# A transformer block on eight cores: first loads on two queues, router tables in PSUM, three low parts of weights by VectorE, extra matmuls early on

## What was changed

The qkv weights are loaded in two halves on two queues (SyncE's and ScalarE's), and the smaller tables follow on ScalarE's. The bias comes as one row and is spread over the partitions by a matmul with ones. The context is split by GpSimd behind its attention work, and not by ScalarE at the head of its list. PE runs small products of ones (one row by 128x128) into a bank that nothing reads yet: 6, then 3 ahead of the projections, 8 behind them. PE turns the k stack when only that is ready. The tables of the router (prob, key, above, count) lie in PSUM, so that each operation on 64 columns in that chain has an operand there; the gate product of tile 1 moves into the chain. The low parts of weight tiles 0, 1 and 2 are made by VectorE, those of 0 and 1 between the moments and the use of the square root that GpSimd computes.

```diff
     def sync(sp):
         sp.dma_start(xT[:], ...).then_inc(x_loaded, 16)
-        sp.dma_start(w_qkv[:], ...).then_inc(x_loaded, 16)
-        sp.dma_start(b_qkv[:], a["b_qkv"].to_broadcast([P, QKV])).then_inc(tables_loaded, 16)
-        sp.dma_start(rope[:], a["rope"]).then_inc(tables_loaded, 16)
-        sp.dma_start(ident[:], a["ident"]).then_inc(masks_loaded, 16)
-        sp.dma_start(gmask[:], a["gmask"]).then_inc(masks_loaded, 16)
+        sp.dma_start(w_qkv[:, 1, :], a["w_qkvT"][P:2 * P, :]).then_inc(x_loaded, 16)
+        sp.wait_ge(x_loaded, 48)
...
+        def load_tables():
+            act.dma_start(w_qkv[:, 0, :], a["w_qkvT"][0:P, :]).then_inc(x_loaded, 16)
+            act.dma_start(b_row[:], a["b_qkv"]).then_inc(row_loaded, 16)
+            act.dma_start(rope[:], a["rope"]).then_inc(tables_loaded, 16)
+            act.dma_start(ident[:], a["ident"]).then_inc(masks_loaded, 16)
+            act.dma_start(gmask[:], a["gmask"]).then_inc(masks_loaded, 16)
...
         def first():
-            meanwhile(act)          # ScalarE: split_context
+            load_tables()
             stack_q()
...
+        meanwhile(pool)             # GpSimd: split_context, after turn(1)
         pool.wait_ge(rest_loaded, 48)
...
+        def keep_busy(times):
+            for _ in range(times):
+                pe.matmul(bank_s[1][:, 0:P], ones[:], ones[:], start=True, stop=True)
+
+        def spread_bias():
+            pe.wait_ge(ones_set, 1)
+            keep_busy(6)
+            pe.wait_ge(row_loaded, 16)
+            pe.matmul(bank_y[:, 0:QKV], ones[:], b_row[:], start=True, stop=True).then_inc(bias_spread, 1)
...
-            if r == 0:
+            if r == 0 and b == 0:
+                pe.wait_ge(k_stacked, 1)
+            elif r == 0 or (r == 1 and b == 0):
                 pe.wait_ge(stacked, b + 1)
...
-        pe.wait_ge(x_loaded, 32)
+        spread_bias()
+        keep_busy(3)
+        pe.wait_ge(x_loaded, 48)
         for b in range(NB):
             project(b)
+        keep_busy(8)
         pe.wait_ge(masks_loaded, 32)
...
+    route_psum = {n: banks[2][:, NT + i * NB * NE:NT + (i + 1) * NB * NE].rearrange("p (b e) -> p b e", b=NB)
+                  for i, n in enumerate(("prob", "key", "above", "count"))}
...
-        split_low(0)                # GpSimd
-        norm.root(pool, 0, FIRST)
-        for t in range(1, AHEAD):
-            split_low(t)
-        for b in range(1, NB):
+        for b in range(NB):
             norm.root(pool, b, FIRST + b)
         for t in range(AHEAD, TILES):
             split_low(t)
...
         norm.moments(dve, stats, b)
+        first_low(dve, b)
         norm.apply(dve, x, x, b, FIRST + b).then_inc(x_normed, 1)
+
+    def first_low(dve, t):
+        dve.wait_ge(w_high, t + 1)
+        dve.tensor_tensor(w_l[t][:], e.raw[t][:], w_h[t][:].bitcast(F32), ALU.subtract).then_inc(w_first, 1)
...
-            link(dve.scalar_tensor_tensor(out=equal[:], in0=count[:], scalar=float(TOP), in1=equal[:], op0=ALU.is_le, op1=ALU.mult))
+            link(dve.scalar_tensor_tensor(out=equal[:], in0=count, scalar=float(TOP), in1=equal[:], op0=ALU.is_le, op1=ALU.mult))
             gate(0)
-            link(dve.tensor_tensor(above[:], above[:], equal[:], ALU.add))
-            link(dve.tensor_tensor(prob[:], prob[:], above[:], ALU.mult))
-            link(dve.tensor_reduce(rowsum[:], prob[:], AX_X, ALU.add))
+            link(dve.tensor_tensor(picked[:], above, equal[:], ALU.add))
+            link(dve.tensor_tensor(prob, prob, picked[:], ALU.mult))
+            link(dve.tensor_reduce(rowsum[:], prob, AX_X, ALU.add))
             link(dve.reciprocal(rowsum[:], rowsum[:]))
+            gate(1)
...
             enter_norm(dve, b)
+            if b == NB - 1:
+                for t in range(NB, AHEAD):
+                    first_low(dve, t)
             enter_low(dve, b)
         route()
...
         for t in range(STEPS):
-            if early[t] and t >= 1:
+            if early[t] and t >= 2:
                 gate(t)
```

More of the change, by code:

```diff
@@ L104, in _ @@
         def _(pool):
-            A.gpsimd(pool)
+            A.gpsimd(pool, L.split_context)
             B.load_first(pool)
@@ L114, in _ @@
         def _(act):
-            end_a = A.scalar(act, L.split_context, lambda act: B.split_pair(act, 0))
+            end_a = A.scalar(act, lambda act: B.split_pair(act, 0))
             L.affine(act, 0)
@@ L196, in stage_a @@
     b_qkv, b_o = sb("b_qkv", [P, QKV], F32), sb("b_o", [P, D], F32)
+    ones, b_row = sb("ones", [1, P], F32), sb("b_row", [1, QKV], F32)
     rope, gmask = sb("rope", [P, 2, HD], F32), sb("gmask", [STACK, HALF], F32)
@@ L211, in stage_a @@
     x_loaded, tables_loaded, masks_loaded, rest_loaded = (sem("a_" + n) for n in ("x_loaded", "tables_loaded", "masks_loaded", "rest_loaded"))
+    ones_set, row_loaded, bias_spread, k_stacked = (sem("a_" + n) for n in ("ones_set", "row_loaded", "bias_spread", "k_stacked"))
     zeroed, biased, qkv_ready, qkv_used = sem("a_zeroed"), sem("a_biased"), sem("qkv_ready"), sem("qkv_used")
@@ L226, in sync @@
         sp.dma_start(xT[:], a["xT"].rearrange("(c p) t -> p c t", p=P)).then_inc(x_loaded, 16)
-        sp.dma_start(w_qkv[:], a["w_qkvT"].rearrange("(c p) n -> p c n", p=P)).then_inc(x_loaded, 16)
-        sp.dma_start(b_qkv[:], a["b_qkv"].to_broadcast([P, QKV])).then_inc(tables_loaded, 16)
-        sp.dma_start(rope[:], a["rope"]).then_inc(tables_loaded, 16)
-        sp.dma_start(ident[:], a["ident"]).then_inc(masks_loaded, 16)
-        sp.dma_start(gmask[:], a["gmask"]).then_inc(masks_loaded, 16)
+        sp.dma_start(w_qkv[:, 1, :], a["w_qkvT"][P:2 * P, :]).then_inc(x_loaded, 16)
+        sp.wait_ge(x_loaded, 48)
         sp.dma_start(w_o[:], a["w_oT"].rearrange("(c p) n -> p c n", p=P)).then_inc(rest_loaded, 16)
@@ L237, in stage_a, with scalar @@
     rot_k = rot[:, D:HEADS * HD].rearrange("p (h c) -> p h c", h=2)
-    def scalar(act, meanwhile, at_end):
+    def scalar(act, at_end):
+        def load_tables():
[4 more added lines that the diff above has]
+            act.dma_start(gmask[:], a["gmask"]).then_inc(masks_loaded, 16)
         def stack_q():
@@ L311, in scalar, with gpsimd @@
         return end
-    def gpsimd(pool):
+    def gpsimd(pool, meanwhile):
         for i in range(2):
@@ L357, in turn @@
             pool.tensor_tensor(k_stack[:, :, 1, :], rot_k, k_stack[:, :, 0, :].bitcast(F32), ALU.subtract).then_inc(stacked, 1)
-        pool.wait_ge(tables_loaded, 32)
+        pool.wait_ge(tables_loaded, 16)
         for b in range(NB):
@@ L389, in turn_first @@
             link(dve.tensor_copy(k_stack[:, :, 2, :], rot_k))
-            dve.tensor_tensor(k_stack[:, :, 1, :], rot_k, k_stack[:, :, 0, :].bitcast(F32), ALU.subtract)
+            dve.tensor_tensor(k_stack[:, :, 1, :], rot_k, k_stack[:, :, 0, :].bitcast(F32), ALU.subtract).then_inc(k_stacked, 1)
             dve.wait_ge(stack_high, 1)
@@ L433, in first @@
         def first():
-            dve.wait_ge(tables_loaded, 32)
-            link(dve.tensor_scalar(b_qkv[:, 0:D], b_qkv[:, 0:D], float(HD) ** -0.5, None, ALU.mult))
+            dve.memset(ones[:], 1.0).then_inc(ones_set, 1)
+            dve.wait_ge(bias_spread, 1)
+            dve.tensor_scalar(b_qkv[:, 0:D], bank_y[:, 0:D], float(HD) ** -0.5, None, ALU.mult)
+            link(dve.tensor_copy(b_qkv[:, D:QKV], bank_y[:, D:QKV]))
             bias(0)
+            dve.wait_ge(tables_loaded, 16)
             turn_first()
@@ L659, in sync, with split_context @@
             sp.dma_start(e.wc_raw[gp % 2][:], a["wc_pairs"][gp]).then_inc(wc_loaded[gp % 2], 16)
-    def split_context(act):
-        act.wait_ge(ctx_loaded, 16)
-        act.activation(e.c_h[:], e.ctxT[:], ACT.Copy).then_inc(c_high, 1)
+    def split_context(pool):
+        pool.wait_ge(ctx_loaded, 16)
+        pool.tensor_copy(e.c_h[:], e.ctxT[:]).then_inc(c_high, 1)
     def set_up(dve):
@@ L1190, in late_buffers @@
     e.cwT = sb("cwT", [P, NT], F32R)
-    names = ("logit", "prob", "key", "above", "equal", "count")
+    names = ("logit", "equal", "picked")
     e.small = {n: sb("r_" + n, [P, NB, NE], F32) for n in names}
@@ L1194, in late_buffers @@
     e.negmax, e.rowsum, e.nabove = (sb("r_" + n, [P, NB], F32) for n in ("negmax", "rowsum", "nabove"))
-    e.cw_high, e.cw_stack = sb("cw_high", [P, NB, 2, NE], F32R), sb("cw_stack", [P, NB, 2, 2, NE], F32)
+    e.cw_stack = sb("cw_stack", [P, NB, 2, 2, NE], F32)
     return e
@@ L1214, in stage_c @@
     cwT_ready, cwT_kept = sem("cwT_ready"), sem("cwT_kept")
+    w_first = sem("e_w_first")
     w_high, w_ready, tile_done, sum_ready = sem("e_w_high"), sem("e_w_ready"), sem("e_tile_done"), sem("e_sum_ready")
@@ L1219, in stage_c, with w_split @@
     own = lambda b: slice(b * T, (b + 1) * T)
+    route_psum = {n: banks[2][:, NT + i * NB * NE:NT + (i + 1) * NB * NE].rearrange("p (b e) -> p b e", b=NB)
+                  for i, n in enumerate(("prob", "key", "above", "count"))}
     FIRST = 2 * NB
+    def w_split(eng, t):
```

(44 more changed lines are left out.)

## The program it belongs to

```python
# per core: 2 batches x 128 tokens, 256 features
x = layernorm(x + attention(x))             # 32 query heads, 8 key heads, head size 8, rotary tables
x = layernorm(x + cross_attention(x, ctx))  # own and context keys, inputs rounded to 8 bits
x = layernorm(x + ffn(x))

def ffn(x):
    logits = x @ gate_w.T                        # 32 experts
    rw, scores = softmax(logits), sigmoid(logits)
    sel = top_k(scores, 4)                       # on equal scores the lower index first
    w = rw[sel] / rw[sel].sum()
    a_e = silu(x @ Wg_e) * (x @ Wu_e) * w_e      # every expert; the others have w_e = 0
    return sum_e a_e @ Wd_e + 0.05 * (the same with 16 small experts)
```

## Baseline

| | before |
|---|---|
| time, median of 3 | 309.94 us (309.78 to 310.19) |
| the profiled execution: its time, and the span of its slowest core | 310.08 us, 308.2 us |
| spans of the 8 cores | 305.3 to 308.2 us |
| PE busy, PEld busy | 241.9 us (78%), 207.1 us (67%) |
| DVE, ACT, POOL busy | 211.2, 182.0, 160.4 us |
| the chain that ended last, by engine | PE 43%, DVE 30%, ACT 10%, POOL 8% |
| granted TensorE clock (share of full speed) at 8 to 16, 16 to 20, 20 to 30 us | 0.95, 0.50, 0.56 |
| the same at 195 to 206, 206 to 214, 214 to 250 us | 0.64, 0.73, 0.97 |
| PE busy of the 36 us from 214 to 250 us | 34.27 us |

### One profiled run, no edit

How to read it: one execution, slowest core, us unless ns; L and a number is a source line. 1 busy time by engine, 2 the same in 40 slices (tenths; PEclk the granted TensorE clock), 3 DMA queues, 4 the chain that set the end, 5 groups by cost and what they waited for, 6 DMA issues and landing times.

```text
span 308.2 us, 4908 instructions; the slowest of 8 cores (305.3 to 308.2 us)
## 1 busy us (share of the span) xinstructions
PE 241.9 (78%) x1550; PEld 207.1 (67%) x1550; DVE 211.2 (69%) x597; ACT 182.0 (59%) x506; POOL 160.4 (52%) x180
## 2 busy tenths in 40 slices
PE   2578988564789879879896724675988999999992
PEld 1257555252677758759685612575988999999991
DVE  0457886799657889898898888395455555555554
ACT  1158886245778778977779641163656566565630
POOL 3181001438446594864646135163777587888822
PEclk9956999859599999999999985586999999999998
DMA  7816300209770509413004002114354366662001
GB/s 112 212 56 206 69 1 0 68 6 267 221 263 1 204 5 338 157 51 69 2 0 68 3 25 77 53 58 116 125 163 125 97 195 187 172 180 75 0 0 35
DMA packets 11273, 31.31 MB, mean 102 GB/s; under 512 B 2544, under 2 KB 4464, under 8 KB 10608
## 3 DMA queue, kind: packets, MB, share of 16 engines
q1 hardware_dynamic: 9952, 20.00, 22.9%
q0 software_dynamic: 1296, 11.01, 12.0%
HBM read 32.84 MB, written 0.26 MB: 107 GB/s over the span
## 4 chain that ended last, share of the span: by engine, by line
PE 43%; DVE 30%; ACT 10%; POOL 8%; issue 4%; DMA 3%; SPq 1%; POOLq 0%; DVEq 0%; ACTq 0%
PE bank L1456 6%; PE bank L1458 6%; PE bank L1457 6%; ACT sb_probs L258 3%; PE bank L1473 3%; POOL sb_b_probs L821 3%; PE bank L1475 3%; PE bank L1474 3%; DVE sb_b_st L932 3%; DVE sb_b_magic L613 3%; DMA sb_ctxT<-ctxT 3%; PE bank L1095 3%; ACT sb_b_probs L892 2%; PE bank L1110 2%; PE bank L1465 2%
## 5 line engine op out<-in xcount | busy, mean ns | idle before, releaser
L1254 POOL TENSOR_TENSOR sb_e_wl<-sb_e_raw,sb_e_wh 128x768 fp32r<-128x768 f32 x40 | 74.3, 1861 | 33.1 <-ACT sb_e_wh L1274 33.1
L1456 PE MATMUL bank<-sb_x_h,sb_e_wh 128*128 128x256 f32 x160 | 46.8, 292 | 4.6 <-DVE sb_e_gated L1350 4.6
L1457 PE MATMUL bank<-sb_x_h,sb_e_wl 128*128 128x256 f32 x160 | 46.3, 289 | 0.0
L1458 PE MATMUL bank<-sb_x_l,sb_e_wh 128*128 128x256 f32 x160 | 46.1, 288 | 0.0
L1312 ACT ACTIVATE sb_e_hid_h<-bank 128x256 fp32r<-128x256 f32 x40 | 15.4, 385 | 34.3 <-DVE bank L1398 32.0
L1456 PEld LDWEIGHTS bank<-sb_x_h,sb_e_wh 128*128 128x128 f32 x160 | 31.7, 198 | 5.0 <-DVE sb_e_gated L1350 5.0
L1274 ACT ACTIVATE sb_e_wh<-sb_e_raw 128x768 fp32r<-128x768 f32 x40 | 33.7, 845 | 0.0
L1457 PEld LDWEIGHTS bank<-sb_x_h,sb_e_wl 128*128 128x128 f32 x160 | 31.7, 198 | 0.0
L1458 PEld LDWEIGHTS bank<-sb_x_l,sb_e_wh 128*128 128x128 f32 x160 | 31.7, 198 | 0.0
L821 POOL TENSOR_TENSOR sb_b_probs<-sb_b_probs,sb_b_precip 128x512 f32<-128x512 f32 x16 | 19.7, 1230 | 20.5 <-DVE sb_b_precip L955 20.5
L1400 DVE TENSOR_TENSOR sb_e_hid_l<-bank,sb_e_hid_h 128x256 fp32r<-128x256 f32 x40 | 17.0, 425 | 19.5 <-ACT sb_e_hid_h L1312 19.5
(11 more groups left out here) (189 smaller groups left out, 675.4 us busy)
## 6 DMA issues: line engine op xcount, KB each, us to landing
sb_e_raw<-w_tiles SPq DMA_DIRECT2D x40, 384.0 KB, 3.8
sb_w<-w_pairs POOLq DMA_DIRECT2D x4, 1536.0 KB, 8.0
sb_sel<-sel POOLq DMA_DIRECT2D x1, 2560.0 KB, 10.8
sb_wc_raw<-wc_pairs SPq DMA_DIRECT2D x4, 512.0 KB, 4.8
sb_wp<-wproj_pairs POOLq DMA_DIRECT2D x4, 512.0 KB, 7.7
sb_w_qkv<-w_qkvT SPq DMA_DIRECT2D x1, 384.0 KB, 4.9
sb_xT<-xT SPq DMA_DIRECT2D x1, 256.0 KB, 3.0
sb_w_o<-w_oT SPq DMA_DIRECT2D x1, 256.0 KB, 7.4
```

Of the source, the lines that this page charges most:

```text
L1254: pool.tensor_tensor(w_l[k][:], e.raw[t % RAWS][:], w_h[k][:].bitcast(F32), ALU.subtract).then_inc(w_ready, 1)
L1456: pe.matmul(bank[:, 0:NT], w_h[k][:, col], e.x_h[:, c, :], start=(c == 0), stop=False)
L1457: pe.matmul(bank[:, 0:NT], w_l[k][:, col], e.x_h[:, c, :], start=False, stop=False)
L1458: mm = pe.matmul(bank[:, 0:NT], w_h[k][:, col], e.x_l[:, c, :], start=False, stop=(c == KC - 1))
```

## Timing with the edit

Faster: a run takes 3.1% less time than it did.

The changed kernel takes 300.31 us (median of 4 runs, 299.87 to 300.76), against 310.02 us of the kernel before in the same runs (309.78 to 310.19). The ratio is 0.9687, with a 95% interval of 0.9669 to 0.9706: 3.1% faster, 9.7 us, inside the forecast range of 292.0 to 302.5 and 3.3 us above the forecast.

What follows compares the result with a forecast made beforehand. PE was taken to wait on serial chains at stage A's head and stage C's entry, and to be the limit itself from 214 us. 309.9 - 5 - 8.5 is 296.4 us, taken as 297.0; range 292.0 to 302.5.

Steps and rivals of the forecast that it cites:

- stage A: Head of the kernel: stacks ready earlier without the context, 3.3 us, plus PE at full clock, 2 us; about 5 us.
- stage C: Its entry and router: VectorE operations no longer held beside GpSimd and a low clock avoided; about 8.5 us saved.
- the low clock: Before the experts: PE's low clock of 206 to 214 us avoided, within the 8.5 us; no separate size stated.
- The entry of stage C: Before the logits: three held VectorE operations freed, 4.6 us, counted as 3.8 because PE is busy; 0.8 given back.
- The give-back: Before the logits: VectorE's three low parts may hold GpSimd's tiny steps for the square root, costing 0.8 us.
- The router: Three operations of 1.4 to 1.9 us fall to about 0.2, saving 4.5 us; PE last; first weighting near 205.
- full clock for the scores: Head of the kernel: about 6 us of chained PE work at clock 0.5 to 0.56, kept at full clock, 2 us less.

Runs made afterwards that it cites:

- the stage C part alone: Kernel before plus low parts of tiles 0 to 2 on VectorE, router tables in PSUM and earlier gate product; head-of-kernel changes left out: 301.09 us.
- the stage A part alone: Kernel before plus loads on two queues, bias by matmul, context split by GpSimd and all 17 small products; no low-part or router-table changes: 308.93 us.
- the three experiments on stage A: Changed kernel without all 17 small products, 297.90 us; without only the 8 behind the projections, 299.18 us; the stage A part alone, 308.93 us.

## Afterwards

### Why the prediction was right about the total and wrong about stage A

The forecast was 297 us: 5 us from the head of stage A, 8.5 us from stage C. The kernel takes 300.31 us. Stage C was right; stage A was sized nearly four times too large (5 us said, 1.3 measured with its part of the change alone).

**The main cause.** The gain is made in stage C, by VectorE operations that no longer wait for GpSimd. With the stage C part alone the kernel took 301.1 us (9.4 us less than before), with the stage A part alone 308.9 (1.3 less). In the kernel before, six operations of VectorE with every operand in SBUF met one of GpSimd's low parts (1.8 to 1.9 us each; a low part is what the rounded high part of a weight tile leaves) and took 1.4 to 2.0 us in place of 0.2 to 0.4: three at the entry of stage C and three in the router. With the four router tables put back into SBUF, and nothing else, those in the router were back at 1.92, 1.44 and 1.84 us and the kernel took 304.9 us, 5.6 less than before in place of 9.7. With the three low parts put back on GpSimd those at the entry were back at 1.80, 1.94 and 1.96 us and the kernel took 302.7, 7.7 less than before. These two account for 4.1 and 2.0 us by these gains, 4.6 and 2.4 by the medians of the kernels, and in the mean of the eight cores of the profiles for 4.5 and 3.2. The remaining 1.3 to 3.3 us of stage C were not taken apart; in them are the earlier gate product of tile 1 (before, ScalarE and TensorE waited for it until 210.8 us) and the low clock that TensorE had until after 214 us (0.65 granted from 213 to 218 us). The Trainium skill says in GPSIMD Engine Reference, Key points, that GpSimd shares its SBUF interfaces with VectorE and contends with VectorE instructions that have two SBUF inputs or run in a 2-port mode. With that rule the runs agree for the router: its held operations have two SBUF inputs of 64 columns, and with one input in PSUM they take 0.22 us in the midst of five low parts. Two of those held at the entry have only one tensor as input, in SBUF; whether they run in such a mode is not to be seen in the profile.

**The entry of stage C: right.** Said: 4.6 us of holding, 0.8 of it hidden behind the last product of batch 0, 0.8 given back because VectorE's new low parts hold GpSimd's small steps; net 3.0. Measured between the traces: 3.1, and 3.2 in the mean of the eight cores. The give-back was seen: GpSimd's addition for the square root grew from 0.23 to 0.84 us beside VectorE's low part of 0.93. Behind the moments of batch 0 this was hidden as the last product ran, behind those of batch 1 it was on the chain.

**The router: right.** Said: three operations fall from 1.4 to 1.9 us to 0.2, 4.5 us in all, TensorE's early tiles come to be last, first weighting near 205 us. Measured: 0.22, 0.22 and 0.23 us (4.5 in all), TensorE's early tiles done at 202.84 us and VectorE's chain at 202.29, and 204.3. Of the 9.1 us by which that came earlier 0.8 had been gained upstream, so 8.3 are stage C's own, and 8.4 were said. The term was a little low in all: 8.5 said, 9.2 between the traces (10.0 less 0.8), 9.4 with the stage C part alone. Beside the held operations (3.0 and 4.5 us) the forecast left 1.0 us for the low clock; the traces have 1.6 beside them, 0.7 ahead of the first weighting and 0.9 behind it. Behind it 1.0 us was lost again when only the tables went back to SBUF, so most of that 0.9 hangs on the router too.

**Stage A: the step that failed.** Said: weights and tables come a little earlier, the stacks are ready near 11.3 us, the eight products behind the projections end near 12.3, and full clock for the scores gives 2 us; 5 in all. The context's load did leave the chain as said. But:

- The start of the projections was later, not earlier: 7.3 us in the mean of the cores against 5.8. Ahead of them TensorE now waits for the bias row, spreads it (1.6 us) and runs products of ones. The loads in two queues had landed a little earlier: SyncE's next load, which waits for them, was issued at 5.7 us in the mean (5.3 without the products), where the projections before began at 5.8. But TensorE couldn't use that: even without the products the projections began at 6.1 us, on every core 1.5 us after the start of the bias row's matmul. The Trainium skill says in Trainium Kernel Development and Optimization, Key Constraints, that transfers issued from several queues share the same 16 DMA engines and that this saves only the issue time. With that this trace agrees: the first half of the weights was issued at 0.73 us, not 1.22, and the gain at the landing was no more than that.
- The small products stand in TensorE's list in front of work that is ready. The k stack was ready at 13.35 us and turned at 14.72. Without the eight behind the projections the kernel took 299.2 us, without all 17 it took 297.9: they cost 2.4 to 2.9 us together, about half of it each group. The forecast counted 1.0 us for the eight (stacks ready near 11.3 us, products done near 12.3; they were done at 14.8) and nothing for the nine ahead of the projections. For the eight only a part of the cost was seen: they delayed the first scores on the three slowest cores, by 0.4 to 0.8 us, and by 0.3 us in the mean of the cores.
- The clock was not kept. On all 8 cores it was 0.50 from 20 to 22 us, with the products as without, and the scores' matmuls lasted as before (0.79 us at 19.34, 0.79 before at 20.61). Of the 2 us for the clock only 1.0 came: the turned stacks ran at full clock (1.3 us from the start of k to the end of q on the slowest core, 2.3 before). But so they did on seven of the eight cores without any product, once the context was out of their way (the q stack alone in 1.08 us, on the eighth core in 1.94). With the stage A part alone, all products in it, it took 1.8 us on two cores and 1.0 to 1.2 on the others.

Within stage A every miss made the gain smaller, and stage C gave 0.7 us more than said, which hid a part of that. That the time lay in the range says nothing for the working of stage A: the range was wide enough for most of it to be missing.

### What to carry to other kernels

Where a short chain on VectorE runs while GpSimd works on large SBUF tiles, look in the timeline for VectorE operations that last as long as GpSimd's: putting one operand of each into a free PSUM bank (4.1 to 4.6 us here), or the GpSimd work into VectorE's own waits (2.0 to 2.4 us here), frees the chain. Filler matmuls for the clock stand in order in TensorE's list: first look whether the clock is low where the work runs, and don't place filler where real work may come ready before it ends. When loads are split or a table is made by a matmul, add up the new order on TensorE from the first load on, for the term that starts the chain moves all that follows.

### What the runs showed of the hardware

- The holding goes both ways: GpSimd's addition on 128x1 took 0.23 us alone and 0.84 us beside VectorE's subtraction of two SBUF tiles of 768 columns (0.93 us).
- A held VectorE operation ended at most 0.3 us behind the end of the low part on GpSimd that it met, whatever its own size: 64 columns 1.92 us, 512 columns of 16 bits 1.96 us, 256 columns 1.94 us. In the changed kernel a reciprocal of 128x2 with its only input in SBUF was not held (0.17 us at 200.74 us, amid five low parts).
- TensorE's granted clock was 1.00 from 0 to 2 us, before any work on it or at its first, on every core of the five profiles in which I looked (before, after, and the three experiments on stage A), and in the kernel before the projections ran at full clock with no matmul ahead of them (1.00 from 6 to 12 us on every core).
- In the changed kernel TensorE was busy without a gap from 8 to 16 us, the last 2 us before the transposes with products of one row, and its clock was at half on that core from shortly after 16 us; on the slowest core of the kernel that kept only the 9 products ahead and was idle for 1.4 us instead, it was 1.00 until 18 us. From core to core of the changed kernel the fall came anywhere between 16 and 20 us, and on the cores of that other kernel anywhere from just before 14 to 20, so these profiles don't show whether the products moved it.
